# VectorE's and GpSimd's order in the first feed-forward part, and two score tiles moved ahead

## The diff under test

In the first feed-forward part VectorE takes the first unit's last gate steps, and the aggregation and variance of two layer norms, earlier; the low half of the second unit's score weights comes ahead of two sets of statistics. GpSimd spreads units 0 and 1 before the first split, and its `inverse_std` steps lie between single splits. The second score tile of the second attention and the transposition of its second unit are issued before the last `down0`, with the copies, maxima and the first exponential that belong to them; the second tile uses another bank. Transposing back and the last `make_vw1` are issued at the same attention step, and later transpositions move by a step.

```diff
@@ -250,7 +250,7 @@
 
         STATS_AT = ({0: 2, 2: 3}, {2: 2 * UNITS + 2, 4: 2 * UNITS + 3, 8: 2 * UNITS + 4})
         AGGR_AT = ({0: 1, 1: 2, 3: 3}, {3: 2 * UNITS + 2, 5: 2 * UNITS + 3, 9: 2 * UNITS + 4})
-        XT_AT = ({0: 1, 2: 2, 4: 3, 7: 4}, {1: 2 * UNITS + 1, 4: 2 * UNITS + 2, 8: 2 * UNITS + 3, 12: 2 * UNITS + 4})
+        XT_AT = ({0: 1, 2: 2, 4: 3, 7: 4}, {1: 2 * UNITS + 2, 5: 2 * UNITS + 3, 12: 2 * UNITS + 4})
 
 
         TAIL_GLT, TAIL_GLT_SB, TAIL_GL, TAIL_EXP, TAIL_WT = 15, 16, 16, 17, 18
@@ -262,9 +262,10 @@
         HBANK = BANK[2:5]
 
         VW_AT = 2
+        EARLY = 2
 
         def score_bank(i, s):
-            return BANK[2 + (s + i) % 2]
+            return BANK[4] if (i, s) == (1, 1) else BANK[2 + (s + i) % 2]
 
         SPLIT_AT = {4: 0, 5: 1, 6: 2, 8: 3}
         ROUND_AT = {2: 2, 3: 3, 4: 4, 7: 5, 8: 6, 11: 7, 12: 8}
@@ -445,19 +446,26 @@
             pool.wait_ge(in_square, 16)
             pool.wait_ge(pt_ps[0], STEPS[0] - 2)
             inverse_std(UNITS)
-            for u in range(UNITS):
+            for u in range(2):
                 spread(KB, 0, u)
-                if u >= 2:
-                    inverse_std(UNITS + u + 2)
                 spread(VB, 1, u)
-                if u == 0:
-                    inverse_std(UNITS + 1)
-                split_low(1 + 2 * u)
-                if u == 1:
-                    inverse_std(UNITS + 2)
-                split_low(2 + 2 * u)
-                if u == 1:
-                    inverse_std(UNITS + 3)
+            split_low(1)
+            inverse_std(UNITS + 1)
+            split_low(2)
+            spread(KB, 0, 2)
+            spread(VB, 1, 2)
+            inverse_std(UNITS + 2)
+            split_low(3)
+            inverse_std(UNITS + 3)
+            split_low(4)
+            spread(KB, 0, 3)
+            spread(VB, 1, 3)
+            inverse_std(UNITS + 4)
+            split_low(5)
+            split_low(6)
+            inverse_std(UNITS + 5)
+            split_low(7)
+            split_low(8)
             attention(1)
 
 
@@ -554,9 +562,24 @@
                 bank = AUX if isinstance(n, int) else WORK
                 nc.scalar.activation(glT, bank[0:EXPERTS, :], ACT.Copy).then_inc(glT_sb, 1)
 
+            def exponential(i, t):
+                u, k = divmod(t, PER_UNIT)
+                if i == 1 and k == 0:
+                    act_e.wait_ge(ln_inv, 2 * UNITS + u + 1)
+                act_e.wait_ge(s_sub[i], t + 1)
+                if i == 0:
+                    last = nc.scalar.activation(SC[t % 6], SC[t % 6], ACT.Exp)
+                else:
+                    last = nc.scalar.activation(SC[t % 6], SC[t % 6], ACT.Exp, scale=rs[:, 2 * UNITS + u, k:k + 1])
+                last.then_inc(p_exp[i], 1)
+
+            def early_scores_out(s):
+                act_e.wait_ge(s_ps[1], s + 1)
+                nc.scalar.activation(SC[s], score_bank(1, s)[:], ACT.Copy).then_inc(s_sb[1], 1)
+
             def attention(i):
                 for s in range(STEPS[i] + LAG_PT):
-                    if s < STEPS[i]:
+                    if s < STEPS[i] and (i == 0 or s >= EARLY):
                         u = s // UNIT_STEPS[i]
                         if i == 0 and s % UNIT_STEPS[i] == 0:
                             act_e.wait_ge(ln_inv, u + 1)
@@ -573,22 +596,13 @@
                         else:
                             last = nc.scalar.activation(SC[s % 6], score_bank(i, s)[:], ACT.Copy)
                         last.then_inc(s_sb[i], 1)
-
                         if i == 1 and s - 1 in XT_AT[1]:
                             transposed_high(XT_AT[1][s - 1])
                     if i == 1 and s == TAIL_GLT_SB:
                         gate_logits_out(0)
                     t = s - LAG_EXP
-                    if 0 <= t < STEPS[i]:
-                        u, k = divmod(t, PER_UNIT)
-                        if i == 1 and k == 0:
-                            act_e.wait_ge(ln_inv, 2 * UNITS + u + 1)
-                        act_e.wait_ge(s_sub[i], t + 1)
-                        if i == 0:
-                            last = nc.scalar.activation(SC[t % 6], SC[t % 6], ACT.Exp)
-                        else:
-                            last = nc.scalar.activation(SC[t % 6], SC[t % 6], ACT.Exp, scale=rs[:, 2 * UNITS + u, k:k + 1])
-                        last.then_inc(p_exp[i], 1)
+                    if 0 <= t < STEPS[i] and (i, t) != (1, 0):
+                        exponential(i, t)
                     if i == 1 and s == STEPS[1] + LAG_PT - 1:
 
                         silu_of(0, 0)
@@ -596,6 +610,9 @@
                     if t >= 0:
 
                         act_e.wait_ge(pt_ps[i], t + 1)
+                        if i == 1 and t == 0:
+
+                            act_e.wait_ge(raw_split, 1 + LOADS)
                         if t >= 8:
                             act_e.wait_ge(o_ps[2 * i], t - 7)
                         nc.scalar.activation(PT[t % 8], BANK[4 + t % 2][:].rearrange("p (c n) -> p c n", c=4),
@@ -681,6 +698,10 @@
                 if g in ROUND_AT:
                     round_high(ROUND_AT[g])
             ffn_tail(UNITS - 1, 0)
+            early_scores_out(0)
+            transposed_high(2 * UNITS + 1)
+            early_scores_out(1)
+            exponential(1, 0)
             ffn_tail(UNITS - 1, 1)
             attention(1)
 
@@ -870,14 +891,17 @@
                 nc.vector.tensor_tensor(xtl[:, xt(q % UNITS)], XT[:], xth[:, xt(q % UNITS)].bitcast(f32),
                                         ALU.subtract).then_inc(xt_lo, 1)
 
+            def largest(i, s):
+                dve.wait_ge(s_sb[i], s + 1)
+                if i == 1 and s < 6:
+
+                    dve.wait_ge(p_norm[0], STEPS[0])
+                nc.vector.reduce_max(smax[:, s % 6, :], heads_of(SC[s % 6], LANES), AX.X).then_inc(s_max[i], 1)
+
             def attention(i):
                 for s in range(STEPS[i] + LAG_RES):
-                    if s < STEPS[i]:
-                        dve.wait_ge(s_sb[i], s + 1)
-                        if i == 1 and s < 6:
-
-                            dve.wait_ge(p_norm[0], STEPS[0])
-                        nc.vector.reduce_max(smax[:, s % 6, :], heads_of(SC[s % 6], LANES), AX.X).then_inc(s_max[i], 1)
+                    if s < STEPS[i] and (i == 0 or s >= EARLY):
+                        largest(i, s)
                     if s in AGGR_AT[i]:
                         norm_aggregate(AGGR_AT[i][s])
                     if i == 1 and s == LN_AT:
@@ -1023,24 +1047,25 @@
                                     ALU.mult).then_inc(mask_done, 1)
             top_two(0, 1)
             norm_stats(UNITS + 1)
-            relu_low(CH0)
-            ffn_tail(0, 0)
             top_two(0, 2)
             top_two(0, 3)
             norm_aggregate(UNITS + 1)
             norm_variance(UNITS + 1)
+            relu_low(CH0)
+            ffn_tail(0, 0)
             relu_low(CH0 + 1)
             transposed_low(UNITS + 2)
             norm_stats(UNITS + 2)
+            norm_aggregate(UNITS + 2)
+            norm_variance(UNITS + 2)
             top_two(1, 0)
             relu_low(CH0 + 2)
             top_two(1, 1)
             ffn_tail(0, 2)
-            norm_aggregate(UNITS + 2)
-            norm_variance(UNITS + 2)
             relu_low(CH0 + 3)
             top_two(1, 2)
             top_two(1, 3)
+            ffn_tail(1, 0)
             norm(UNITS + 3)
             norm_stats(UNITS + 4)
 
@@ -1048,7 +1073,8 @@
                 for c in range(CH0):
                     relu_low(u * CH0 + c)
                     if c == 0:
-                        ffn_tail(u - 1, 0)
+                        if u > 2:
+                            ffn_tail(u - 1, 0)
                         norm_aggregate(UNITS + u + 2)
                         norm_variance(UNITS + u + 2)
                     if c == 1:
@@ -1060,6 +1086,9 @@
                     if c == 3:
                         if u == UNITS - 1:
                             ffn_tail(u, 0)
+                            largest(1, 0)
+                            transposed_low(2 * UNITS + 1)
+                            largest(1, 1)
                         top_two(u, 2)
                         top_two(u, 3)
                     if c == CH0 - 1 and u < UNITS - 1:
@@ -1225,7 +1254,7 @@
             def attention(i, begin_next):
                 nch = HEADS[i] // 4
                 for s in range(STEPS[i] + LAG_AV):
-                    if s < STEPS[i] and (i, s) != (1, 0):
+                    if s < STEPS[i] and (i == 0 or s >= EARLY):
                         scores(i, s)
                     t = s - LAG_PT
                     if t in (0, 1) and i == 0:
@@ -1432,8 +1461,10 @@
                 if c == 1 and u == UNITS - 1:
 
                     pe.wait_ge(mask_done, 1)
-                    pe.wait_ge(h0_lo, g + 1)
                     scores(1, 0)
+                if c == 2 and u == UNITS - 1:
+                    transpose_x(2 * UNITS + 1)
+                    scores(1, 1)
```

(3 more changed lines are left out.)

## What the kernel has to compute

```python
x = x + tanh(g_xattn[0]) * L0_xattn(layernorm(x), ctx)   # 8 heads of 64
x = x + tanh(g_ffn[0])   * L0_ffn(layernorm(x))          # relu(x @ w1) @ w2, weight: sum of the top 2 gates
x = x + tanh(g_xattn[1]) * L1_xattn(layernorm(x), ctx)   # 16 heads of 8, scores masked
x = x + tanh(g_ffn[1])   * L1_ffn(layernorm(x))          # 8 experts, top 4, and a shared one: SwiGLU
```

## Where the time went without the edit

| | before |
|---|---|
| median of 3 runs (lowest to highest) | 347.73 us (346.18 to 347.94) |
| the profiled execution | 346.36 us, span 344.5 us |
| TensorE busy | 321.4 us, 93% |
| VectorE busy | 242.5 us, 70% |
| ScalarE busy | 206.6 us, 60% |
| GpSimd busy | 213.4 us, 62% |
| chain that ended last, by engine | TensorE 70%, VectorE 11%, GpSimd 9%, ScalarE 4%, DMA 3% |

### Its profile

One profiled execution on the slowest core, in us unless ns is written; L12 is line 12 of the kernel. 1 busy time (PEld: TensorE's weight loads), 2 busy tenths in 40 slices (PEclk: granted clock), 3 DMA queues, 4 the chain that ended last, 5 costly groups with the idle time before them and its releaser, 6 DMA issues.

```text
span 344.5 us, 5467 instructions
## 1 busy us (share of the span) xinstructions
PE 321.4 (93%) x1706; PEld 263.7 (77%) x1706; DVE 242.5 (70%) x636; ACT 206.6 (60%) x376; POOL 213.4 (62%) x188
## 2 busy tenths in 40 slices
PE   4979987899399999899999999999999999999995
PEld 4668975777298898688778888778888778888884
DVE  3888777787768876666786666687666588566664
ACT  2587755373477876476555676555575556555553
POOL 3399439997758980865554565554565654666662
PEclk9999999999789999999999999999999999999999
DMA  7400254200000002600005300004400004400000
GB/s 225 185 1 3 68 207 138 69 2 0 0 2 1 2 0 67 221 0 0 3 0 180 138 0 0 0 0 157 159 0 0 0 0 136 172 8 2 0 2 31
DMA packets 8936, 18.77 MB, mean 54 GB/s; under 512 B 1139, under 2 KB 1620, under 8 KB 8916
## 3 DMA queue, kind: packets, MB, share of 16 engines
q1 hardware_dynamic: 8484, 17.87, 15.4%
q10 hardware_dynamic: 432, 0.66, 0.5%
HBM read 17.40 MB, written 1.11 MB: 54 GB/s over the span
## 4 chain that ended last, share of the span: by engine, by line
PE 70%; DVE 11%; POOL 9%; ACT 4%; DMA 3%; issue 1%; DVEq 0%; ACTq 0%; POOLq 0%
PE bank L1169 13%; PE bank L1171 13%; PE bank L1170 13%; PE bank L1522 6%; PE bank L1524 6%; PE bank L1523 6%; PE bank L1265 3%; POOL ewl L410 2%; POOL arena L425 2%; POOL arena L420 2%; PE bank L1243 2%; POOL rs L395 1%; DVE ssum L888 1%; DVE smax L880 1%; DVE act_lo L974 1%
## 5 line engine op out<-in xcount | busy, mean ns | idle before, releaser
L997 DVE TENSOR_TENSOR bank<-arena,bank 128x512 f32<-128x512 f32 x95 | 66.0, 694 | 62.1 <-POOL arena L483 60.5
L631 ACT ACTIVATE arena<-bank 128x512 f32<-128x512 f32 x95 | 56.8, 598 | 60.7 <-PE bank L1171 60.3
L483 POOL TENSOR_TENSOR arena<-arena 128x512 f32<-128x512 f32 (+1 forms) x47 | 60.8, 1293 | 43.4 <-ACT arena L631 43.4
L1169 PE MATMUL bank<-xt_hi,ewh 128*128 (+2 forms) x193 | 76.7, 397 | 0.0
L1171 PE MATMUL bank<-xt_hi,ewl 128*128 (+2 forms) x193 | 75.5, 391 | 0.0
L1170 PE MATMUL bank<-xt_lo,ewh 128*128 (+2 forms) x193 | 74.9, 388 | 0.0
L1145 DVE TENSOR_TENSOR act_lo<-bank,act_hi 128x512 fp32r<-128x512 f32 x95 | 64.9, 683 | 0.4
L692 ACT ACTIVATE act_hi<-bank 128x512 fp32r<-128x512 f32 x95 | 56.9, 599 | 13.8 <-DVE bank L997 8.9
L1171 PEld LDWEIGHTS bank<-xt_hi,ewl 128*128 128x128 f32 x193 | 36.2, 188 | 8.3
L1170 PEld LDWEIGHTS bank<-xt_lo,ewh 128*128 128x128 f32 x193 | 36.3, 188 | 7.6
L1169 PEld LDWEIGHTS bank<-xt_hi,ewh 128*128 128x128 f32 x193 | 36.3, 188 | 7.2
(11 more groups left out here) (183 smaller groups left out, 569.2 us busy)
## 6 DMA issues: line engine op xcount, KB each, us to landing
arena<-gate_scratch SPq DMA_DIRECT2D x16, 256.0 KB, 6.3
ew_raw<-ew_dram SPq DMA_DIRECT2D x4, 576.0 KB, 3.8
arena<-ew_dram SPq DMA_DIRECT2D x4, 576.0 KB, 4.1
g_hi<-gate_scratch SPq DMA_DIRECT2D x8, 256.0 KB, 3.3
g_lo<-gate_scratch SPq DMA_DIRECT2D x8, 256.0 KB, 4.6
vw<-gate_scratch SPq DMA_DIRECT2D x4, 256.0 KB, 5.7
X<-x_dram SPq DMA_DIRECT2D x3, 256.0 KB, 5.2
out_dram<-X SPq DMA_DIRECT2D x3, 256.0 KB, 2.0
```

Of the source, the lines that this page charges most:

```text
L483: nc.gpsimd.tensor_tensor(silu[0:rows, r, :], silu[0:rows, r, :], wb[n][0:rows, :], ALU.mult).then_inc(silu_gated, 1)
L631: nc.scalar.activation(silu[:, j % 3, :], hbank(j)[:], ACT.Silu).then_inc(silu_done, 1)
L997: nc.vector.tensor_tensor(vbank(j)[:], silu[:, j % 3, :], vbank(j)[:], ALU.mult).then_inc(act_done, 1)
L1169: nc.tensor.matmul(out_, h, mh, start=True, stop=False)
```

## Timing with the edit

Change in run time: -2.7%.

The change makes the kernel faster: 337.81 us median (337.61 to 338.02, four runs) against 347.17 us (346.18 to 347.94) in the same comparison, a ratio of 0.9732 with a 95% interval of 0.9702 to 0.9762. The profiled execution's span falls from 344.5 to 335.9 us, by 8.6 us.

What follows compares the result with a forecast made beforehand. TensorE was taken as last to wait: 4.38 us of stops plus 5.29 us of later waits gave 9.67 us; about 2 us from the clock was offset by GpSimd's pacing. 347.73 - 9.7 = 338.0 us, range 335.0 to 342.0.

Steps and rivals of the forecast that it cites:

- The three stops, 4.38 us, should nearly all go.: First feed-forward part: TensorE's waits for gate weights (0.87 us), spread keys (2.18) and score weights' low half (1.33) nearly vanish.
- The reordering of GpSimd: First feed-forward part: spreading two units before the first split helps remove TensorE's stops, among them 2.18 us for spread keys.
- GpSimd sheds its 5.83 us, the last split ends about 5 us sooner, the first subtraction starts near 78.: GpSimd's idling for VectorE before a normalisation step goes; second attention's first subtraction moves from 84.49 us to near 78.
- Both later waits, 5.29 us, off the path.: Second attention's start: TensorE's waits for first normalised probabilities (1.55 us) and second unit's transposed low half (3.74) go.
- A steady clock should return about 2 us more.: Second attention's start: TensorE's granted clock, which dropped there, stays steady and returns about 2 us.
- About 2 us off again, as GpSimd becomes the pacer.: First attention tiles: GpSimd's 1.05 us subtraction and equal multiplication pace them, VectorE's early maxima delay gate steps; about 2 us lost.
- The experts' part keeps its length.: Experts' part: bound by TensorE, its length is unchanged, so the gain ahead of it reaches the end.
- The way to slower: If splits still end near 82.7 us, ScalarE's first exponential delays its feed-forward copy about 2 us; 349.8 us; slower 0.03.

Runs made afterwards that it cites:

- early part and the first of VectorE's moves: Early part alone plus, on VectorE, first unit's last gate steps and second norm's aggregation and variance ahead of the two low halves; 338.76 us, ratio 0.9769.

## Review

### Why the prediction was right

The forecast was 338.0 us in a range of 335.0 to 342.0 us; the kernel took 337.81 us. The direction, the size and most of the mechanism held; the parts of the sum did not all, and that the median came so close is partly luck.

**Main cause.** Call the second score tile, the second unit's transposition and what belongs to them the early part, and the rest of the change the reordering. The gain has two parts: GpSimd starts the second attention's first subtraction 4.8 us sooner, and the rest from there takes 3.8 us less, since TensorE no longer stops for the second unit's low half and its clock stays up.

| kernel | first subtraction, us | span, us | from there to the end | median, us |
|---|---|---|---|---|
| before | 84.49 | 344.5 | 260.0 | 347.17 |
| reordering alone | 81.26 | 341.8 | 260.5 | 343.49 |
| full change, early transposition put back | 79.11 | 339.9 | 260.8 | 341.90 |
| early part alone | 82.74 | 338.7 | 256.0 | 340.82 |
| early part and the first of VectorE's moves | 80.46 | 336.4 | 255.9 | 338.76 |
| full change | 79.66 | 335.9 | 256.2 | 337.81 |
| full change, GpSimd's order put back | 79.76 | 335.9 | 256.1 | 337.77 |
| full change, last split done twice | 82.29 | 338.6 | 256.3 | 340.90 |

The first subtraction moves from 84.49 to 79.66 us, 4.83 us sooner; the rest shrinks from 260.0 to 256.2 us, by 3.77 us; together 8.6 us of span. (The medians of before were 347.17 to 347.77 us in the three comparisons.) All five kernels with the early transposition have the same rest within 0.4 us, whatever was done to the feed-forward part, and all three without it have 3.7 to 4.9 us more. Delaying the first subtraction by 2.63 us, with GpSimd's last split done twice and nothing else changed, cost 2.7 us of span: in the changed kernel GpSimd has no slack, and its sooner end was needed for the gain. Whether TensorE's stops in the feed-forward part have slack is open, for no run delayed TensorE alone, and the two engines arrive together: in the full change TensorE waits only 0.30 us for what comes behind GpSimd's first subtraction. With the reordering alone GpSimd is not the gate; its last split ends at 79.69 us and it waits 1.57 us for VectorE's maximum.

**"The three stops, 4.38 us, should nearly all go."** They went, but two stops of 0.77 and 0.48 us came for VectorE's low halves, and with the reordering alone, which removes all three, the span shrank by 2.7 us. The sum put the whole 4.38 us down as gain.

**The reordering of GpSimd.** The prediction named its spread ahead of the first split as part of the gain. With that order alone put back the kernel took 337.77 us against 337.81. What ended the splits sooner is VectorE's earlier variance: moving it and the gate steps ahead of it forward, on top of the early part, cut GpSimd's wait for it from 5.92 to 3.23 us, ended the last split at 80.18 instead of 82.64 us and brought 340.82 down to 338.76 us. GpSimd's own order only shifts its wait for VectorE, from 3.23 us in front of the first split to 2.81 us behind the third.

**"GpSimd sheds its 5.83 us, the last split ends about 5 us sooner, the first subtraction starts near 78."** Mis-sized. The last split ends only 3.0 us sooner (82.69 to 79.73 us), because of the new 2.81 us wait, and the subtraction starts at 79.66. It had begun 1.8 us behind the split before, waiting for VectorE's maximum. The early part, which copies the first tile's scores and takes their maximum sooner, took that away, so 4.83 us came of 3.0 and 1.8; the prediction did not name the 1.8.

**"Both later waits, 5.29 us, off the path."** The 3.74 us wait went: with the early transposition put back (and the third and fourth units' three steps later, as before) it returned at 3.68 us, and the kernel took 341.90 us. The 1.55 us wait did not go; TensorE waits 1.66 us for the third tile's probabilities instead of the first's.

**"A steady clock should return about 2 us more."** Right. Before, TensorE needed 4.99 us from the fifth tile's score matmuls (93.00) to the sixth's (97.99), of which a transposition took 0.57; after, the same work without it takes 2.51 us (84.76 to 87.27). That is 1.9 us, and the granted clock of that stretch was 0.50 to 0.53 before and 1.00 after. The rows, the first of before, the other two of after:

```profile
97.99 0.48 PE L1214 MATMUL bank<-g_hi,xt_hi 128*128 128x512 f32 x1
```

```profile
84.76 0.48 PE L1243 MATMUL bank<-g_hi,xt_hi 128*128 128x512 f32 x1
...
87.27 0.47 PE L1243 MATMUL bank<-g_hi,xt_hi 128*128 128x512 f32 x1
```

**About 2 us off again, as GpSimd becomes the pacer.** Right in kind, too small in size: in the chain that ended last GpSimd stands alone from 61.55 to 80.74 us, and again from 87.02 to 96.07 us. From 40 to 100 us TensorE's stops of over 0.2 us fell from 10.24 to 3.62 us, by 6.6 us; the prediction had 9.67 us of stops less this deduction, 7.7 us. With 1.9 us for the clock that makes 8.5 of the 8.6 us of span, where the forecast had 9.7. The medians came closer to it (347.17 - 337.81 = 9.4 us), since the profiled execution of before, at 346.36 us, was one of its shorter ones: that much is luck.

**"The experts' part keeps its length."** Nearly: from its first matmul to the end 215.9 us before (128.61 to 344.5) and 216.2 us after (119.72 to 335.9).

**The way to slower** needed splits that still ended near 82.7 us. With the early part alone they did (82.64 us), and the kernel was still 5.8 us shorter in span than before: TensorE, its three stops still there, came to the feed-forward copy at 85.14 us and waited 0.17 us for it. With the full change and the last split delayed to 82.3 us the wait was there, 3.11 us, and the kernel took 340.90 us.

### What to carry to other kernels

When the bottleneck engine's stops are removed, look at which engine then has no slack at the next stage's entrance: here GpSimd had none, and what moved it was not its own order but how early VectorE handed it a small result. An operand that a later step needs (a low half behind several other steps in an engine's program) is worth issuing early even if the engine that makes it gains nothing, above all where the wait brings the clock down, as the 3.7 us wait did here. To see which of several reorderings pays, put each back alone: GpSimd's new order, a large part of the diff, was worth nothing measurable once VectorE's was in place.

### What the runs showed of the hardware

In the profiled executions TensorE's granted clock fell in every kernel with a stop of 3.7 us at the attention's start, and in none of the others, not even where TensorE stood 3.11 us for ScalarE's copy: there it is 1.00 in the stretches on either side. The other three executions of that kernel had a mean granted clock of 0.994 to 0.995, though, against 1.000 in the profiled one and 0.989 to 0.995 where the 3.68 us stop stood, and one execution with the first of VectorE's moves had 0.992; so it may fall without a 3.7 us stop too, and where it fell in these is not recorded. Nor does a run separate the length of the stop from the shorter stop of 1.40 to 1.55 us that stood ahead of it in all three kernels. After the 3.68 us stop the clock stayed at 0.50 for some 5 us though TensorE was at work from 88.12 us on, so the stop cost more than its length. The Trainium skill ("TensorE: Matmul & The Clock Gate", Part 1: The HAM clock gate) gives the array's clock two states, 1.2 and 2.4 GHz; the trace agrees, with 0.50 and 1.00 in the stretches that hold one level only.

The scatter goes with the clock. In seven runs the kernel before took 346.47 to 350.73 us at a mean granted clock of 0.976 to 0.989; the full change took 337.61 to 338.02 us at 0.998 to 1.0.

GpSimd's power step on 128x4 elements takes 1.0 us in the rows, as long as its subtraction on 128x512 (1.05 us). In the kernel after, eight such steps from 41 to 94 us are a cost that the number of elements does not suggest.
